# The first feed-forward layer chunk by chunk, with four sums in PSUM and its weights in a ring

**Trace summary.** The page is one execution under the profiler, slowest core; times in us unless marked ns, Lnnn a source line. Parts: engine busy times, 40 slices in busy tenths (PEclk is TensorE's granted clock), DMA queues, the critical chain, the costliest instruction groups (busy, mean ns, idle before and its releaser), DMA issues. The chain is left out here.

```text
span 924.9 us, 11933 instructions
## 1 busy us (share of the span) xinstructions
PE 694.3 (75%) x3696; PEld 489.6 (53%) x3700; DVE 569.9 (62%) x1444; ACT 373.2 (40%) x658; POOL 354.6 (38%) x384
## 2 busy tenths in 40 slices
PE   4914199999899999669997498759990553549793
PEld 3814066666566666546775344546670342444583
DVE  3576945455355455474886787653878987655353
ACT  1228044444444444243653336452343854242231
POOL 3835444544354544600038430155423005035253
PEclk9865599999999999776998699859985666758897
DMA  8000000000000000490000000030000000000313
GB/s 341 1 0 1 0 1 0 1 1 1 0 0 0 0 0 0 158 255 0 2 1 1 1 1 0 1 47 1 1 2 0 1 0 1 1 1 32 86 39 114
DMA packets 17428, 25.28 MB, mean 27 GB/s; under 512 B 5488, under 2 KB 13808, under 8 KB 16224
## 3 DMA queue, kind: packets, MB, share of 16 engines
q1 hardware_dynamic: 16128, 22.07, 7.8%
q0 software_dynamic: 1248, 2.57, 0.9%
HBM read 19.50 MB, written 5.13 MB: 27 GB/s over the span
## 5 line engine op out<-in xcount | busy, mean ns | idle before, releaser
L561 POOL TENSOR_TENSOR act_lo<-act_buf,act_hi 128x512 fp32r<-128x512 f32 x100 | 128.3, 1283 | 148.2 <-ACT act_hi L536 148.0
L546 ACT ACTIVATE silu_buf<-bank 128x512 f32<-128x512 f32 x100 | 60.2, 602 | 140.3 <-PE bank L468 140.2
L580 DVE TENSOR_TENSOR prod_buf<-bank,silu_buf 128x512 f32<-128x512 f32 x88 | 60.8, 691 | 84.9 <-PE bank L468 84.9
L466 PE MATMUL bank<-hT_hi,weights_hi 128*128 x200 | 89.1, 446 | 0.2 <-ACTq L527 0.2
L468 PE MATMUL bank<-hT_hi,weights_lo 128*128 x200 | 80.2, 401 | 0.0
L467 PE MATMUL bank<-hT_lo,weights_hi 128*128 x200 | 80.1, 400 | 0.0
L585 DVE TENSOR_TENSOR act_buf<-bank,prod_buf 128x512 f32<-128x512 f32 x88 | 60.9, 692 | 21.7 <-PE bank L518 21.5
L241 ACT ACTIVATE h<-x,shift,rstd 128x128 f32<-128x128 f32 x96 | 40.4, 484 | 74.4 <-POOL shift L232 74.4
L227 POOL TENSOR_SCALAR shift<-mv 128x4 f32<-128x4 f32 x36 | 10.0, 277 | 151.2 <-DVE mv L208 149.0
L536 ACT CAST act_hi<-act_buf 128x512 fp32r<-128x512 f32 x100 | 61.2, 612 | 2.6 <-DVE act_buf L585 2.6
L466 PEld LDWEIGHTS bank<-hT_hi,weights_hi 128*128 128x128 f32 x200 | 38.4, 192 | 25.1 <-issue 20.1
(11 more groups left out here) (404 smaller groups left out, 1650.4 us busy)
## 6 DMA issues: line engine op xcount, KB each, us to landing
w_p<-p_dram SPq DMA_DIRECT2D x1, 1536.0 KB, 8.8
sorted_x<-zero SPq DMA_DIRECT2D x1, 1483.5 KB, 21.0
w_ga<-ga_dram SPq DMA_DIRECT2D x1, 1408.0 KB, 11.6
w_up<-up_dram SPq DMA_DIRECT2D x1, 1408.0 KB, 14.5
w_dn<-dn_dram SPq DMA_DIRECT2D x1, 1408.0 KB, 17.4
arena<-sorted_x SPq DMA_DIRECT2D x3, 387.0 KB, 5.5
ctxT<-ctxT_dram SPq DMA_DIRECT2D x1, 1024.0 KB, 6.2
x<-x_dram SPq DMA_DIRECT2D x4, 256.0 KB, 7.5
```

Source lines behind the costliest of these rows:

```text
L466: k.nc.tensor.matmul(out, wh, mh, start=start, stop=False)
L546: nc.scalar.activation(k.silu_buf[:, i % 2, :], ps[i % 2][:, :], k.ACT.Silu).then_inc(s.sg, 1)
L561: k.nc.gpsimd.tensor_tensor(act_lo[:, i % 2, :], k.act_buf[:, i % 2, :], act_hi[:, i % 2, :], k.ALU.subtract).then_inc(s.lo, 1)
L580: nc.vector.tensor_tensor(out[:, i % 2, :], ps[2 + i % 2][:, :], k.silu_buf[:, i % 2, :], ALU.mult).then_inc(s.t, 1)
```

**Starting point.**

| what | value |
|---|---|
| timed executions, median | 925.52 us |
| the profiled execution, span | 924.9 us |
| TensorE busy over the span | 694.3 us (75%) |
| VectorE, ScalarE, GpSimd busy | 569.9, 373.2, 354.6 us |
| first transposes of the layer | 71 us |
| first unit of the expert loop | 115 us |
| upper half of an activation, ScalarE | 612 ns a unit |
| ctxT load, 1,024 KB, issue to landing | 6.2 us |

**Computes.**

```python
scores = jax.nn.sigmoid(x @ gate_w.T)          # x is the layer-normed input, 2048 x 128
sfc = scores + gate_bias[None, :]
# two of four groups by the sum of their two best, then the four best experts in them -> topk_idx
topk_w = jnp.take_along_axis(scores, topk_idx, axis=1)
topk_w = topk_w / (topk_w.sum(-1, keepdims=True) + 1e-20)
combine_w = (jax.nn.one_hot(topk_idx, E) * topk_w[..., None]).sum(1)     # 2048 x 16
act = silu(einsum('th,eih->tei', x, gate_proj)) * einsum('th,eih->tei', x, up_proj)
y = einsum('tei,ehi,te->th', act, down_proj, combine_w)
y = y + silu(x @ shared_gate_w.T) * (x @ shared_up_w.T) @ shared_down_w.T
x_new = x_old + tanh(g_ffn[0]) * y
```

**Patch.** The loop runs chunk by chunk, with the four quarters inside, and four PSUM banks hold the four sums until the end. The three shared chunks come first, and VectorE makes their products between the steps of the routing. The weights of a chunk are split two chunks ahead into a ring of four slots, and the split tokens are made by VectorE. The down product lags three units instead of two. The combine weights are transposed once, stored to DRAM, and spread by DMA over the partitions, chunk by chunk, into three SBUF buffers, which VectorE reads in place of a PSUM bank; the 0/1 matrix, its building by GpSimd and its matmul are gone. The 100 units are written out without a loop.

```diff
+CX0 = CS0 + C0
+UNITS0 = CX0 * NQ
+LOADS0 = 5
+LAG0 = 3
+SLOTS0 = 4
+WIDE0 = 3
...
-    "ga0": [("gate0", E0 * I0)],
-    "up0": [("upp0", E0 * I0)],
-    "dn0": [("down0", C0 * D)],
-    "sh0": [("sgate0", CS0 * P), ("sup0", CS0 * P), ("sdown0", CS0 * D)],
+    "wx0": [("experts0", CX0 * 3 * P)],
...
-            for pack in ("p1", "sh0", "ga0", "up0", "dn0"):
-                sp.dma_start(col["all_" + pack], k.ins[pack]).then_inc(k.loaded[pack], 16)
+            sp.dma_start(col["all_p1"], k.ins["p1"]).then_inc(k.loaded["p1"], 16)
+            n = CX0 // LOADS0 * 3 * P
+            for i in range(LOADS0):
+                sp.dma_start(col["experts0"][:, i * n:(i + 1) * n], k.ins["wx0"][:, i * n:(i + 1) * n]).then_inc(k.experts_loaded[i], 16)
...
-            select_done = k.select_done
-            for j in range(3):
-                if j == 0:
-                    nc.gpsimd.memset(k.select16[:, :], 0.0).then_inc(select_done, 1)
-                pool.wait_ge(select_done, j + 1)
-                v = k.select16[:, :].rearrange("p (e i) -> p e i", e=E0)
-                nc.gpsimd.affine_select(out=v, in_=v, compare_op=ALU.not_equal, fill=1.0, base=-E0 * j,
-                                        pattern=[[-1, E0], [0, I0]], channel_multiplier=1).then_inc(select_done, 1)
...
+def wide_rows(c):
+    at, parts = c * P, []
+    while at < (c + 1) * P:
+        e = at // I0
+        end = min((c + 1) * P, (e + 1) * I0)
+        parts.append((e, at - c * P, end - c * P))
+        at = end
+    return parts
...
+def experts0_tensor(k, pe, s, upper, lower, hT_parts, act_hi, act_lo, yT, comb, cw_ready):
+    nc, ps, ident = k.nc, k.ps, k.col["ident"]
+    def down(i):
+        c, q = expert_unit(i)
+        pe.wait_ge(s.lo, i + 1)
+        split_matmul(k, ps[4 + q][:, :], experts0_weights(upper, lower, c)[2], (act_hi[:, i % SLOTS0, :], act_lo[:, i % SLOTS0, :]),
+                     c == 0, c == CX0 - 1).then_inc(s.down, 1)
+    def turn_weights():
+        pe.wait_ge(cw_ready, 1)
+        pe.wait_ge(s.sg, CS0 * NQ + 1)
+        for j in range(2):
+            m = nc.tensor.transpose(ps[0][:, j * P:(j + 1) * P], comb[:, j * P:(j + 1) * P], ident)
+        m.then_inc(s.cw_bank, 1)
+    def turn(q):
+        if q == 0:
+            pe.wait_ge(s.sg, UNITS0)
+            pe.wait_ge(s.t, UNITS0)
+        pe.wait_ge(s.yT, q + 1)
+        for j in range(TQ):
+            m = nc.tensor.transpose(ps[q][:, j * P:(j + 1) * P], yT[:, q * W + j * P:q * W + (j + 1) * P], ident)
+        m.then_inc(s.y, 1)
+    def unit(i):
+        c, q = expert_unit(i)
+        gate, up, _ = experts0_weights(upper, lower, c)
+        moving = tuple(v[:, q * W:(q + 1) * W] for v in hT_parts)
+        if q == 0:
+            pe.wait_ge(s.w_lo, c + 1)
+        if c == 0:
+            pe.wait_ge(s.h_lo, q + 1)
+        if i >= 2:
+            pe.wait_ge(s.sg, i - 1)
+        if i == CS0 * NQ + 2:
+            pe.wait_ge(s.cwT, 1)
+        split_matmul(k, ps[i % 2][:, :], gate, moving, True, True).then_inc(s.g_bank, 1)
+        if i >= 2:
+            pe.wait_ge(s.t, i - 1)
+        split_matmul(k, ps[2 + i % 2][:, :], up, moving, True, True).then_inc(s.u_bank, 1)
+        if i >= LAG0:
+            down(i - LAG0)
+        if i == CS0 * NQ + 1:
+            turn_weights()
+    def rest():
+        for i in range(2, UNITS0):
+            unit(i)
+        for q in range(NQ):
+            if q >= 1:
+                down(UNITS0 - LAG0 + q - 1)
+            turn(q)
+    return unit, rest
+def experts0_scalar(k, act, s, upper, act_hi, yT):
+    nc, ps = k.nc, k.ps
+    def weights(c):
+        if c % (CX0 // LOADS0) == 0:
+            act.wait_ge(k.experts_loaded[c // (CX0 // LOADS0)], 16)
+        if c >= SLOTS0:
+            act.wait_ge(s.down, (c - SLOTS0 + 1) * NQ)
+        nc.scalar.copy(upper[:, c % SLOTS0, :], k.col["experts0"][:, c * 3 * P:(c + 1) * 3 * P]).then_inc(s.w_hi, 1)
+    def high(i):
+        if i < CS0 * NQ:
+            act.wait_ge(s.t, i + 1)
+        else:
+            act.wait_ge(s.a, i - CS0 * NQ + 1)
+        if i >= SLOTS0:
+            act.wait_ge(s.down, i - SLOTS0 + 1)
+        nc.scalar.copy(act_hi[:, i % SLOTS0, :], k.act_buf[:, i % 2, :]).then_inc(s.hi, 1)
+    def units():
+        for i in range(UNITS0):
+            c, q = expert_unit(i)
+            act.wait_ge(s.g_bank, i + 1)
+                act.wait_ge(s.t, i - 1)
+            if i == CS0 * NQ + 1:
+                act.wait_ge(s.cw_bank, 1)
+                nc.scalar.copy(k.small[:, 0:2 * P], ps[0][:, 0:2 * P]).then_inc(s.cwT, 1)
+                high(i - 1)
+            if q == 2 and 1 <= c < CX0 - 2:
+                weights(c + 2)
+        high(UNITS0 - 1)
+        for q in range(NQ):
+            act.wait_ge(s.down, UNITS0 - NQ + q + 1)
+            nc.scalar.copy(yT[:, q * W:(q + 1) * W], ps[4 + q][:, :]).then_inc(s.yT, 1)
+    return weights, units
+def experts0_gpsimd(k, pool, s, upper, lower, act_hi, act_lo):
+    G, SUB = k.nc.gpsimd, k.ALU.subtract
+    def weights(c):
+        pool.wait_ge(s.w_hi, c + 1)
+        G.tensor_tensor(lower[:, c % SLOTS0, :], k.col["experts0"][:, c * 3 * P:(c + 1) * 3 * P], upper[:, c % SLOTS0, :], SUB).then_inc(s.w_lo, 1)
+    def units():
+        for i in range(UNITS0):
+            c, q = expert_unit(i)
+            pool.wait_ge(s.hi, i + 1)
+            G.tensor_tensor(act_lo[:, i % SLOTS0, :], k.act_buf[:, i % 2, :], act_hi[:, i % SLOTS0, :], SUB).then_inc(s.lo, 1)
+            if q == 2 and 1 <= c < CX0 - 2:
+                weights(c + 2)
+    return weights, units
+def experts0_vector(k, dve, s, wide):
+    nc, ps, MULT = k.nc, k.ps, k.ALU.mult
+    def product(i):
+        shared = i < CS0 * NQ
+        out = k.act_buf if shared else k.prod_buf
+        dve.wait_ge(s.sg, i + 1)
+        dve.wait_ge(s.u_bank, i + 1)
+        if shared and i >= 2:
+            dve.wait_ge(s.lo, i - 1)
+        nc.vector.tensor_tensor(out[:, i % 2, :], ps[2 + i % 2][:, :], k.silu_buf[:, i % 2, :], MULT).then_inc(s.t, 1)
+    def weigh(i):
+        c, q = expert_unit(i)
+        x = c - CS0
+        if q == 0:
+            dve.wait_ge(s.wide[x % WIDE0], wide_due(x))
+        dve.wait_ge(s.t, i + 1)
+        dve.wait_ge(s.lo, i - 1)
+        nc.vector.tensor_tensor(k.act_buf[:, i % 2, :], wide[:, x % WIDE0, q * W:(q + 1) * W], k.prod_buf[:, i % 2, :], MULT).then_inc(s.a, 1)
+    def units():
+        for i in range(CS0 * NQ, UNITS0):
+            product(i)
+            weigh(i)
+        for q in range(NQ):
+            dve.wait_ge(s.y, q + 1)
+            xq = k.x[:, q * TQ:(q + 1) * TQ, :]
+            nc.vector.scalar_tensor_tensor(xq, ps[q][:, :].rearrange("p (t d) -> p t d", t=TQ), k.tg[:, 4:5], xq,
+                                           MULT, k.ALU.add).then_inc(s.x, 1)
+    return product, units
+def experts0_sync(k, sp, s, wide):
+    sp.wait_ge(s.cwT, 1)
+    for j in range(2):
+        sp.dma_start(k.combine.rearrange("e (t n) -> t e n", t=NT)[8 * j:8 * j + 8], k.small[:, j * P:(j + 1) * P]).then_inc(s.cw_stored, 16)
+    sp.wait_ge(s.cw_stored, 32)
+    for x in range(C0):
+        if x >= WIDE0:
+            sp.wait_ge(s.a, (x - WIDE0 + 1) * NQ)
+        for e, a, b in wide_rows(x):
+            sp.dma_start(wide[a:b, x % WIDE0, :], k.combine[e:e + 1, :].broadcast_to([b - a, NTOK])).then_inc(s.wide[x % WIDE0], 16)
...
+    yT = k.hT[:, :]
+    act_hi, act_lo = (k.scoped(n, [P, SLOTS0, W], f32r) for n in ("act_hi", "act_lo"))
+    upper, lower = (k.scoped(n, [P, SLOTS0, 3 * P], f32r) for n in ("weights_hi", "weights_lo"))
+    wide = k.scoped("combine_wide", [P, WIDE0, NTOK], k.f32)
...
         @block.gpsimd
         def _(pool):
+            weights, units = experts0_gpsimd(k, pool, s, upper, lower, act_hi, act_lo)
+            weights(0)
             norm_gpsimd(k, pool, 2)
-            for name in LOWERS_GPSIMD:
-                whole, upper, lower = parts(name)
-                pool.wait_ge(upper_done, UPPERS.index(name) + 1)
-                nc.gpsimd.tensor_tensor(lower, whole, upper, ALU.subtract).then_inc(lower_g, 1)
-            experts_gpsimd(k, pool, s, chunks, act_hi, act_lo)
+            weights(1)
+            weights(2)
+            units()
         @block.scalar
         def _(act):
-            norm_scalar(k, act, 2, k.x, k.h, transposed_scalar(k, act, 1, ps[0:4]))
-            for pack in ("sh0", "ga0", "up0", "dn0"):
-                act.wait_ge(k.loaded[pack], 16)
-            for name in UPPERS:
-                if name == "h0":
-                    act.wait_ge(logit_bank, NQ)
-                    nc.scalar.activation(scores, ps[4][:, 0:TE], ACT.Sigmoid).then_inc(scored, 1)
-                whole, upper, _ = parts(name)
-                nc.scalar.copy(upper, whole).then_inc(upper_done, 1)
-            for j in range(2):
-                act.wait_ge(cwT_bank, j + 1)
-                nc.scalar.copy(cwT[0:48, j * 2 * W:(j + 1) * 2 * W], ps[4 + j][:, :].bitcast(k.bf16)[0:48, :]).then_inc(cwT_done, 1)
```

(220 more changed lines are left out.)

**Forecast.** The prediction took TensorE as the limit, waiting for VectorE's routing before the expert loop and always busy in it. Its terms, -31 - 23 + 6 + 3 + 7 = -38 us, gave 887 us, range 871 to 915.

**Effect.** New time over old: 0.9321, so faster.

The kernel after takes 860.45 us (median of 4 executions, 859.16 to 864.27) against 924.67 us before (median of 4; the table ahead of the prediction has the median of 3 of them, 925.52): ratio 0.9321, 95% interval 0.9292 to 0.9350, so 64 us less. The forecast was 887 us with a range of 871 to 915.

The account below looks back on a forecast made before the run.

Parts of the forecast that it names:

- what a combine matmul costs: Expert loop on TensorE: removing the 88 combine matmuls, priced at 0.26 us of spacing each, saves 23 us.
- The earlier start: Before the expert loop: TensorE starts the shared expert at about 84 instead of 115 us, covering the routing, -31 us.
- the slow instruction: Routing on VectorE: a 256-column instruction took 6309 ns, exactly as long as the GpSimd subtraction begun just before it.
- VectorE and GpSimd shutting each other out: Expert units: weighting (0.69 us) and GpSimd's subtraction (1.28 us) exclude each other, 0.08 us lost per unit, +7 us over 88.
- one serial chain of weighting, upper half and subtraction: Expert units, strongest opposing case: 3.1 us per unit, costing 67 us instead of 7, ending at 947 us; slower given 0.05.
- The wait for the first combine weights that come by DMA: Combine weights stored, then spread by DMA; three units hide part of the wait, about +6 us once.
- The four sums turned at the end of the layer: End of the layer: all four sums are turned and added only there, +3 us.

**Why the direction was right and the size wrong.**

**The main cause.** The kernel became 64 us faster by two gains: the 88 combine matmuls, worth some 43 us, are gone, and the expert loop starts about 33 us earlier. New waits take about 27 us back, and smaller gains add to the two. With 84 of the 88 combine matmuls left out of the kernel before and nothing else changed, it took 884.2 us instead of 925.0, 0.485 us each, 43 us for 88. In the kernel after, with VectorE's weighting made to read PSUM, a unit of one chunk and one quarter took 2.04 us instead of 2.587, 0.55 us less, 48 us for 88. The 5 us between the two figures are probably the down product's lag of three units instead of two: without the combine matmuls the unit still took 2.105 us, and the weight load ahead of the down product waited for GpSimd 87 times, 22.5 us in all, while the unit of 2.04 us shows no such wait. No run changed the lag alone.

**The step that failed: what a combine matmul costs.** The forecast took the mean spacing of all matmuls in the loop, 0.26 us, and multiplied: -23 us. That mean already held the cost it was used to price. Float32r matmuls of 128 rows follow each other at 0.2275 us in the loop. A combine matmul of 48 rows among matmuls of 128 rows started 0.32 us after its predecessor, and the next two started 0.32 and 0.34 us apart, with no wait for any engine in the trace. With the same matmul padded by zeros to 128 rows, all else kept, the kernel took 901.8 us instead of 925.0; in float32r, but with 48 rows, it took 931.6. So the number of rows is what made it dear and the type is not: of the 0.48 us about 0.20 is the matmul (a unit of 2.304 against 2.105 us without it) and 0.28 the change of rows. For a matmul of 128 rows the forecast's -23 us would have been near, 0.20 us each being 18 us. The 48 rows cost 23 to 25 us more, which is most of the 27 us by which the time lies below the forecast. The Trainium skill, TensorEngine Tiling (Array Packing), section Tiling Modes, states that changing the tiling mode drains TensorE, and lists modes of 64 and of 32 rows. The late starts fit that; no run here shows which mode a 48-row matmul uses.

**The earlier start: -31 us forecast, -33 us measured, right in size, half right in its reason.** The forecast gave it to the overlap of the routing on VectorE with the shared expert on TensorE. With the shared expert's products put behind the routing, the kernel took 871.4 us, so the overlap is worth 11 us. The other 22 us are read from the traces; no run has the chunk-by-chunk splitting alone. Without the long subtractions of whole weight tensors on GpSimd the routing took 13 us instead of 30 and ended at 94 instead of 113 us. Two of its instructions fell from 6.31 and 6.33 us to 0.42 each, 11.8 us in all, and the splitting of the combine weights into three parts, 1.5 us, is gone. The rest is that TensorE makes its first two units before the routing ends. The forecast called the slow instruction exactly as long as the GpSimd subtraction beside it. The two took 6.31 and 6.14 us and ended 0.29 us apart, so one did wait for the other, but the reading was not exact; and the forecast, which had seen this stall, did not count its end as a gain.

**VectorE and GpSimd shutting each other out: +7 us forecast, +10 to 11 us measured, the mechanism right.** The weighting with two SBUF inputs took 1189 ns instead of 692, and GpSimd's subtraction 1503 instead of 1283. With the weighting reading PSUM, the kernel took 850.2 us instead of 860.5 and a unit 2.04 instead of 2.167 us. The Trainium skill, SBUF — State Buffer, section "SBUF: two separate sides", calls the port pair that VectorE and GpSimd share an exclusive lock, held for the whole instruction and taken by a VectorE instruction with two SBUF inputs against a GpSimd one that reads SBUF. The trace agrees: a weighting that began 0.15 us behind a subtraction took 1.68 us, one that came first 0.69 us. In the timelines of the two engines in the kernel after (start, duration):

```profile
249.51 1.28 POOL L597 TENSOR_TENSOR act_lo<-act_buf,act_hi 128x512 fp32r<-128x512 f32 x1
249.66 1.68 DVE L624 TENSOR_TENSOR act_buf<-combine_wide,prod_buf 128x512 f32<-128x512 f32 x1 [0.67 <-POOL act_lo L597]
251.98 0.69 DVE L624 TENSOR_TENSOR act_buf<-combine_wide,prod_buf 128x512 f32<-128x512 f32 x1
252.07 3.00 POOL L597 TENSOR_TENSOR act_lo<-act_buf,act_hi 128x512 fp32r<-128x512 f32 x2 [1.28 <-ACT act_hi L561]
```

The forecast's danger was one serial chain of weighting, upper half and subtraction, 3.1 us a unit, with all lost from 2.8 us on. It did not come: in the trace the two engines take turns, every second weighting comes ahead of a subtraction, and the unit is 2.167 us.

**The wait for the first combine weights that come by DMA: +6 us forecast, about +9 us measured.** VectorE waited 10.1 us for the DMA and TensorE stood for 5.8 us, with 0.6 us before that for the transposed weights. What the forecast left out is the clock after the pause: from 119.4 to 125.4 us the granted clock was 0.50, the lower of its two levels, and 13 matmuls ran where 26 fit at the upper one, 3 us more.

**The four sums turned at the end of the layer: +3 us forecast, +7.5 us measured.** TensorE's order puts the transposes of one quarter ahead of the down product of the next, and those transposes wait for ScalarE's copy. The copies of the kernel after, in its timeline (start, duration, idle before and its cause):

```profile
308.07 0.58 ACT L580 COPY hT<-bank 128x512 f32<-128x512 f32 x1
310.37 0.59 ACT L580 COPY hT<-bank 128x512 f32<-128x512 f32 x1 [1.72 <-PE bank L453]
313.44 0.59 ACT L580 COPY hT<-bank 128x512 f32<-128x512 f32 x1 [2.49 <-PE bank L453]
316.51 0.59 ACT L580 COPY hT<-bank 128x512 f32<-128x512 f32 x1 [2.49 <-PE bank L453]
```

The last quarters cost 3.07 us each in a chain of down product, copy and transposes, the last two at half clock. No run changed the order, so this rests on the trace alone.

**The sum.** -33 (start), -48 (combine matmuls and, probably, the longer lag, 0.55 us a unit), +9 (first combine weights), +7.5 (end), +11 (exclusion) make -53.5 us. The forecast had no term for the turn of the loop. The kernel before ran its 100 units as two turns of 50, and at the turn one step took 8.14 us instead of 2.59: TensorE waited for GpSimd's lower halves of the last units one after the other and worked at half clock behind that (granted clock 0.50 from 249 to 251 us). The 100 units of the kernel after are written out and have no such step. With it the loop before was some 7 us longer than 88 steps of 2.587 and 11 of 2.05 us. Another 4.6 us less was spent in later layers, which the change does not touch. Of those the next layer took 134.1 us before and 131.5 us after, but between 131.8 and 136.1 us in the five experiments. It was at a granted clock of 0.68 from 37 to 57 us behind its start before and 0.82 after, so this part goes with the clock and is not counted as a gain of the change. These leave about 2 us of the 67.5 us between the profiled executions unexplained.

**What to carry to other kernels.**

Price a matmul that is to go by the starts of its neighbours in the timeline, not by the mean spacing of the stream: one of 48 rows among 128-row matmuls cost 0.48 us where 0.23 us is the usual step, and padding it with zeros to 128 rows alone gave back 23 us. A VectorE instruction moved from a PSUM operand to two SBUF operands took turns here with GpSimd's subtraction, so add both durations per unit and compare them with TensorE's: 0.69 and 1.28 us, with 0.25 us for the weights, gave a unit of 2.167 us where TensorE needed 2.04. Pauses of TensorE of 5.8 and 8.8 us cost their length and, after them, 6.0 and 3.7 us at half clock.
